# A fixed merge of four lanes' work, written out as 1843 letters, in place of a greedy choice

## The chip, the cores and the metric

One core of one Trainium2 chip runs the kernel. It has five engines that run side by side, each strictly in its own order: PE (TensorE, the matrix unit), DVE (VectorE), ACT (ScalarE), POOL (GpSimd) and SP (SyncE, which here only issues DMAs). They meet at semaphores. The metric is device time in microseconds (us) from start to end of the program. Lower is better.

## The reference

Four transformer layers are applied one after another to `x` of shape (4, 512, 128), four batch rows of 512 tokens. A second input `ctx_1024` has 77 tokens per row. In short:

```python
def _L0(x, cond, ctx):                     # 16 heads of 8
    x_norm = _ln(x, norm1_w) * (1 + sc_msa) + sh_msa
    x = x + g_msa * self_attention(rope(q), rope(k), v, block mask) @ attn_out_W
    x = x + g_x * cross_attention(ln(x) @ cq_W, ctx @ ck_W, ctx @ cv_W) @ co_W
    return x + g_mlp * (gelu(ln(x) @ mlp_W1 + b1) @ mlp_W2 + b2)
def _L1(x, anchor, ctx):                   # a single-head look-up, then 3 experts under a router
    evidence = softmax(q @ k.T) @ v
    combined = [ln(x), evidence, anchor]
    routed = sum_e(router_probs_e * (silu(combined @ e_w1) @ e_w2))
    return x + sigmoid(silu(combined @ gate_w1) @ gate_w2) * (routed @ out_w)
def _L2(x, ctx, t):                        # cross attention of 16 heads
def _L3(x, c, ctx):                        # self attention, cross attention, MLP, as in L0
```

Every row passes through two self attentions (512 keys), three cross attentions (77 keys), the experts and two MLPs.

## The kernel before, in words

Each batch row is a **lane** (0 to 3). Nearly all its data stays on the chip. The work is cut into 1843 **steps** such as `(lane, "exp", attention, head group, pair)`. The table `STEPS` says which engines a step uses: `"exp": ("pe", "act")` is matmuls on PE and then one activation on ACT that reads their result. For every engine the order of its instructions is simply the order of the steps in one list, `PLAN`, so this one list settles all five queues.

The steps that the text below speaks of:

- `max` (L1562 for self, L1568 for cross attention): PE makes two banks of scores, DVE takes their row maxima (L1334 with the mask of layer 0, L1337 for layer 3, L1339 for cross attention). `max_parts` (POOL, L983 to L986), `max_t` (PE L1574, DVE L1348) and `max_rows` (a DMA of SP, `qs<-mrow`) carry the maxima of a head group back into the operand.
- `exp` (PE L1589 with L1594 for layer 0, L1599 for layer 3, L1601 for cross attention; ACT L1085): scores again, now less their maxima, and the exponential of 1024 columns into `pr`.
- `pv` (PE L1619) multiplies the probabilities by the values, and `pv_out` (ACT L1089) takes the result out. `heads_t` (PE L1627, DVE L1354, L1358), `attn_t` (PE L1634, ACT L1093) and `attn_out` (PE L1644, DVE L1362) end an attention, one right upon the other.
- `ln_stats`, `ln_rstd`, `ln_norm`, `ln_t` (DVE L1276 to L1281, POOL L972, DVE L1289, PE L1516 with ACT L1056): the norm ahead of each part. `rope` is PE L1523 with DVE L1305 to L1308, `parts` DVE L1317 with POOL L991, L992, and `mask_q` DVE L1181, L1183.
- `mlp_h`, `mlp_acc` (L1725, L1730, ACT L1144), `expert_h`, `route` (L1678, L1679, L1712, ACT L1120): MLP and experts.

PSUM has seven banks in `bank` and one for `pv`. `max` and `exp` take two neighbouring banks each and hold them until DVE or ACT has read them. At most two `max` pairs and two `exp` pairs may be under way.

Every lane has five **streams**: its chain, and for an open attention its rows, max, exp and pv. A further stream holds the setup tables. Within a stream the order is fixed. Which stream goes next is decided by `Order.merge`. It keeps a clock for every engine from the table `HOLDS` (us that a step holds an engine), gives each stream's first step the time at which it could start, subtracts tuned numbers (`EAGER`, `URGE`, `OWN`, `FAIR`) and takes the smallest. `run` also writes down `FILL`: where PE would stand idle for over 2 us before the first `pv`, matmuls on a tile of ones are put in (L1743), which compute nothing.

Of the kernel before, what the change touches and what calls it, by code (L numbers as in the profile page):

```python
# [17 lines left out]

# [16 lines left out]
LANES = 4  # L35
# [165 lines left out]
def sequence(s):  # L201
# [10 lines left out]
HOLDS = {"mods": (4.15, 1.5), "mask_q": (1.8,), "mask_swap": (.8,), "mask_t": (.43, .43), "bias_rows": (4., .56), "anchors_": (7., .4), "e2_t": (.6, .6), "e2_out": (1., .7),  # L212
         "ln_stats": (1.45,), "ln_rstd": (1.05,), "ln_norm": (1.07,), "ctx_stats": (2.,), "ln_t": (.44, .7),
         "ctx_norm": (2.5,), "rope": (.86, .82), "part1": (.56,), "parts": (.74, 2.1), "v": (.89, .6), "ctx_t": (.25, .7),
         "ctx_k": (.8, .8), "gate_cols": (.3,), "ctx_v": (.88, 1.9), "gates": (.4, .5), "ctx_split": (1.62,), "max_parts": (1.1,),
         "max_t": (.09, .22), "pv": (.86,), "pv_out": (.5,), "heads_t": (.44, .8), "attn_t": (.44, .5), "attn_out": (.89, .65),
         "proj": (.86, .6), "bias": (1.3,), "mlp_h": (.86, .6), "mlp_acc": (.86,), "mlp_out": (.6,), "mlp_add": (.44, .65), "l1_scores": (.9, .6),
         "l1_exp": (1.25,), "l1_probs": (.6,), "l1_probs_t": (.45, .5), "l1_evidence": (.87, .55), "router": (1.7, .6), "router_exp": (.25,),
         "router_probs": (.5,), "probs_t": (.44, .47), "gate_h": (1.72, .6), "expert_h": (1.72, .6), "weigh": (1.05, 1.26), "gate": (.86, .55),
         "route": (1.74,), "routed": (.65,), "l1_add": (.44, .67), "load": (.8,), "store": (.4,), "part1_out": (.4,), "parts_out": (.85,), "stack": (.42,),  # L220
         "ctx_out": (1.2,), "ctx_stack": (.8,), "max_rows": (.8,)}
# [18 lines left out]
OWN = {"rows": (0.01293, -0.02153, 0.72796, -0.06036, 0.04158),  # L240
       "max": (0.06623, -0.14477, 0.64026, 0.0023, 0.27266),
       "exp": (0.11445, 0.10996, 0.16247, 0.00804, 0.52722),
       "pv": (-0.42342, -0.01241, 0.13311, -0.24504, 0.18239)}
SAME = 0.00436
CLOSING, CORE_PHASE = ("attn_out", "mlp_add", "l1_add"), {0: 0, 1: 1, 2: 4, 3: 5, 4: 6}
FAIR, CAP = 0.0017697, 52.10127


class Order:
# [177 lines left out]
    def run(self, item):  # L427
# [40 lines left out]
        if run is not None:  # L468
            self.held = lane if run else None
# [1340 lines left out]
```

## Time and profile before

| | |
|---|---|
| median of 3 runs | 919.29 us (917.26 to 920.08) |
| the profiled execution's own time | 922.78 us |
| its span, first to last instruction | 920.6 us, so 2.2 us lie around it |
| busy: PE, DVE, ACT, POOL | 819.0, 639.9, 507.6, 178.7 us |
| granted TensorE clock, mean | 0.942 |

```profile
## 2 busy tenths in 40 slices
PE   7878989997888998899999998998878999999788
PEld 7653323323223234444444434322332232323333
DVE  5868988996868855543453545689888888786532
ACT  0113655654546676673537363267566776876663
POOL 0312012012110222200030323122224021112300
PEclk7977999998989999999999898899999999999989
```

Each digit is one of 40 slices of 23 us; 9 means 90% busy or more. PE is busy nearly everywhere. DVE stands at 8 and 9 in the first third (the maxima of layer 0) and again at 60 to 80% of the span (those of layer 3), and at half in the middle (experts), where PE is full. ACT is never full. PEclk is the clock that TensorE was granted, in tenths.

### The profile page before, as it was taken

Reading aid. Unit: us, or ns where it says so; the run is one execution under the profiler, and the core shown is the slowest. Engines: PE = TensorE matmul, PEld = TensorE weight load, DVE = VectorE, ACT = ScalarE, POOL = GpSimd, SP = SyncE. Lnnn points to the kernel's source line nnn. Section 1 sums busy time; section 2 is a strip of 40 time slices with the busy share of each in tenths; the row PEclk is TensorE's granted clock in tenths of the full one; section 3 lists DMA queues with packets and bytes.
Section 4 is the critical chain, followed back from the end, with each engine's and each line's share of the span. In section 5 each row is a group of like instructions: output and inputs, shape, how many; then the busy total and the mean of one; then the engine's idle time right before and its main releaser. Section 6 shows DMA issues by size and latency. Waiting matters only on the chain.

```text
span 920.6 us, 16312 instructions
## 1 busy us (share of the span) xinstructions
PE 819.0 (89%) x5802; PEld 336.4 (37%) x5802; DVE 639.9 (70%) x1661; ACT 507.6 (55%) x671; POOL 178.7 (19%) x444
## 2 busy tenths in 40 slices
PE   7878989997888998899999998998878999999788
PEld 7653323323223234444444434322332232323333
DVE  5868988996868855543453545689888888786532
ACT  0113655654546676673537363267566776876663
POOL 0312012012110222200030323122224021112300
PEclk7977999998989999999999898899999999999989
DMA  9153112212331302000020217014325041212301
GB/s 326 67 138 70 40 49 84 54 53 70 73 88 36 73 3 73 3 7 0 1 70 8 69 42 172 3 41 113 69 59 134 28 100 32 70 42 60 72 3 35
DMA packets 69603, 58.22 MB, mean 63 GB/s; under 512 B 23479, under 2 KB 66563, under 8 KB 69252
## 3 DMA queue, kind: packets, MB, share of 16 engines
q1 hardware_dynamic: 68200, 55.27, 23.5%
q10 hardware_dynamic: 1324, 1.92, 0.6%
q8 instruction: 47, 0.77, 0.4%
q14 instruction: 32, 0.26, 0.1%
HBM read 31.17 MB, written 24.49 MB: 60 GB/s over the span
## 4 chain that ended last, share of the span: by engine, by line
PE 60%; DVE 20%; ACT 7%; issue 5%; DMA 3%; SPq 1%; POOL 1%; ACTq 0%; DVEq 0%; POOLq 0%
PE pv_bank L1619 13%; DVE bank L1334 7%; PE bank L1562 5%; ACT pr L1085 5%; PE bank L1712 3%; PE bank L1678 3%; DVE mx L1337 3%; PE bank L1725 3%; PE bank L1599 3%; PE bank L1679 3%; PE bank L1730 3%; PE bank L1589 3%; PE bank L1531 2%; DVE mx L1339 2%; PE bank L1644 2%
## 5 line engine op out<-in xcount | busy, mean ns | idle before, releaser
L1085 ACT ACTIVATE pr<-bank 128x1024 f32<-128x1024 f32 (+1 forms) x352 | 340.6, 1023 | 119.6 <-PE bank L1594 78.3
L1334 DVE CUSTOM_DVE_ANT_0 bank<-bank,mask_q 128x512 f32<-128x512 f32 x256 | 169.1, 720 | 29.5 <-PE bank L1562 29.2
L1337 DVE TENSOR_REDUCE mx<-bank 128x2 f32<-128x1024 f32 x128 | 153.0, 1221 | 34.0 <-PE bank L1562 32.7
L1619 PE MATMUL pv_bank<-pr,va 128*32 128x512 f32 x1024 | 137.4, 614 | 0.0
L1562 PE MATMUL bank<-ks,qs 49*128 49x512 bf16 x512 | 96.3, 401 | 25.5 <-issue 8.0
L1339 DVE TENSOR_REDUCE mx<-bank 128x8 f32<-128x616 f32 x96 | 72.9, 793 | 28.0 <-PE bank L1568 27.7
L983 POOL CAST mp<-mx 128x16 bf16<-128x16 f32 x80 | 15.9, 199 | 351.1 <-DVE mx L1334 162.0
L1562 PEld LDWEIGHTS bank<-ks,qs 49*128 49x128 bf16 x512 | 23.6, 94 | 123.7 <-issue 49.3
L1589 PE MATMUL bank<-qs,ks 52*64 52x512 bf16 x512 | 55.2, 421 | 13.8 <-DMA qs<-mrow 8.2
L972 POOL TENSOR_TENSOR rstd<-var,eps_pow 128x4 f32<-128x4 f32 x32 | 32.4, 1014 | 170.1 <-DVE var L1281 169.8
L1362 DVE TENSOR_TENSOR x<-x,bank 128x512 f32<-128x512 f32 x28 | 19.3, 688 | 55.0 <-PE bank L1644 30.8
L1619 PE MATMUL pv_bank<-pr,vac 128*32 128x512 f32 x384 | 53.3, 632 | 0.9 <-ACT pr L1085 0.9
L1599 PE MATMUL bank<-qs,ks 52*128 52x512 bf16 x256 | 48.6, 391 | 5.3 <-ACT pr L1085 2.7
L1594 PE MATMUL bank<-mask_k,identb 64*64 64x512 bf16 x256 | 53.2, 405 | 0.0
L1594 PE MATMUL bank<-mask_s,identb 64*64 64x512 bf16 x256 | 52.3, 405 | 0.0
L1120 ACT ACTIVATE hid<-bank,anchors 128x512 f32<-128x512 f32 x24 | 16.5, 686 | 63.7 <-PE bank L1679 63.7
L1089 ACT ACTIVATE u<-pv_bank 128x512 f32<-128x512 f32 x40 | 23.9, 598 | 48.6 <-PE pv_bank L1619 48.6
L1289 DVE TENSOR_SCALAR xn<-x,mv,rstd 128x128 f32<-128x128 f32 x128 | 38.9, 379 | 11.9 <-POOL rstd L972 11.9
L1056 ACT ACTIVATE xt<-bank,affine 128x512 f32<-128x512 f32 x32 | 24.9, 778 | 38.3 <-PE bank L1516 38.3
L1601 PE MATMUL bank<-qs,ksc 52*77 52x512 bf16 x192 | 36.1, 409 | 7.8 <-ACT pr L1085 5.5
L1589 PEld LDWEIGHTS bank<-qs,ks 52*64 52x64 bf16 x512 | 15.1, 108 | 65.6 <-ACT pr L1085 26.0
L1348 DVE COPY mrow<-bank 48x128 bf16<-48x128 bf16 x80 | 16.7, 210 | 27.4 <-PE bank L1574 26.5
(224 smaller groups left out, 1272.7 us busy)
## 6 DMA issues: line engine op xcount, KB each, us to landing
qs<-q_parts SPq DMA_DIRECT2D x80, 192.0 KB, 4.3
q_parts<-xn SPq DMA_DIRECT2D x20, 384.0 KB, 2.6
ks<-k_parts SPq DMA_DIRECT2D x64, 96.0 KB, 2.7
q_parts<-xn SPq DMA_DIRECT2D x20, 256.0 KB, 2.2
k_parts<-u SPq DMA_DIRECT2D x8, 384.0 KB, 2.6
q_parts<-u SPq DMA_DIRECT2D x20, 128.0 KB, 2.1
qs<-mrow SPq DMA_DIRECT2D x160, 6.0 KB
late<-late_w SPq DMA_DIRECT2D x1, 2432.0 KB, 18.2
```

The source lines that it names most:

```text
L972: pool.tensor_tensor(rstd[s][:, :], var[s][:, :], eps_pow[:, 0:1].to_broadcast([P, TB]), ALU.pow).then_inc(pool_done, 1)
L1085: act.activation(pr[0:K, at:at + 2, :], pair(k)[0:K, :, :], ACT.Exp, scale=SCALE).then_inc(act_done, 1)
L1289: ins = dve.tensor_scalar(xn[s][:, t, :], x[s][:, t, :], mv[s][:, t, 0:1], rstd[s][:, t:t + 1], ALU.subtract, ALU.mult)
L1334: ins = dve.tensor_tensor_reduce(b[:, e, :], b[:, e, :], mask_q[:, qb, :], 1.0, -3e38, ALU.add, ALU.max, dst[:, e, g, qb:qb + 1])
L1337: dve.tensor_reduce(dst[:, :, g, qb], b[:, :, :], AX.X, ALU.max).then_inc(dve_done, 1)
L1339: dve.tensor_reduce(dst[:, :, :, 2 * p:2 * p + 2], b[:, :, 0:4 * NK].rearrange("p e (g t n) -> p e g t n", g=2, t=2), AX.X, ALU.max).then_ ...
L1562: ins = pe.matmul(b[:, e, :], qs[s][r:r + MROW, g, qb * P:(qb + 1) * P], ks[s][r:r + MROW, g, :], start=True, stop=True)
L1589: pe.matmul(b[HALF * c:HALF * (c + 1), e, :], ks[s][r:r + ROWS, g, kb * P + HALF * c:kb * P + HALF * (c + 1)], qs[s][r:r + ROWS, g, :], st ...
L1594: ins = pe.matmul(b[HALF * c:HALF * (c + 1), e, :], identb[r:r + HALF, r:r + HALF], m[r:r + HALF, kb, :], start=False, stop=True)
L1599: ins = pe.matmul(b[:, e, :], ks[s][r:r + ROWS, g, kb * P:(kb + 1) * P], qs[s][r:r + ROWS, g, :], start=True, stop=True)
L1601: ins = pe.matmul(b[0:NK, e, :], ksc[s][r:r + ROWS, g, :], qs[s][r:r + ROWS, g, :], start=True, stop=True)
L1619: ins = pe.matmul(b[32 * j:32 * j + 32, :], w, pr[:, n + j, :], start=(hg % 2 == 0 and kb == 0), stop=(hg % 2 == 1 and kb == last), skip_g ...
```

## The change

The greedy choice in `merge` goes, with its tuned numbers. In its place stands a string `MERGE` of 1843 letters in which letter n names the stream whose next step is taken: `a` to `d` are the chains of the four lanes, `e` the tables, and `f` to `u` the rows, max, exp and pv streams of lanes 0 to 3. The streams themselves, the steps and the code of every step stay as they were. `HOLDS` and the other tables of durations get new values; they no longer decide the order, but still decide which PSUM bank a step takes and where filling matmuls go.

```diff
-HOLDS = {"mods": (4.15, 1.5), "mask_q": (1.8,), "mask_swap": (.8,), "mask_t": (.43, .43), ...
+HOLDS = {"mods": (4.04, 2.6), "mask_q": (1.89,), "mask_swap": (0.9,), "mask_t": (0.224, 0.334), ...
...
-TILE_HOLDS = {"max": (.28, .77), "exp": (.215, .95)}
+TILE_HOLDS = {"max": (.154, .71), "exp": (.235, .91)}
...
-LINK = {"pe": .35, "act": .22, "dve": .2, "pool": .15, "sp": 0.}
+LINK = {"pe": .215, "act": .2, "dve": .18, "pool": .11, "sp": .05}
...
-SWITCH = .1
+SWITCH = .096
+MERGE = ("aaeaacedaaaacacaaabacaecaaaacaaccaecaeeebccedecceceggegggggagceafgaefcfcegggcchaaghgahghgaagihfgfihbhacfhaabccggihgcghig"
...
-TABLE_LOAD, TABLE_KEPT = 1.3, -5.46541
...
+TABLE_LOAD = 1.3
...
     def merge(self, chains):
-        streams = [{"chain": chain, "rows": [], "max": [], "exp": [], "pv": []} for chain in chains]
...
-                    key = at[0] - EAGER[name] - URGE[lane][phase[lane] if name == "chain" else CORE_PHASE[items[0][2]] if name != "tables" else 0] - min(FAIR * max(0, left[lane] - min(left)), CAP)
...
-                    if best is None or key < best[0]:
-                        best = key, items
...
-            item = best[1].pop(0)
+
+        streams = [deque(items) for items in chains + [tables()]] + [deque() for _ in range(4 * LANES)]
+        for letter in MERGE:
+            n = ord(letter) - ord("a")
+            self.marks(streams, n, True)
+            item = streams[n].popleft()
             self.run(item)
...
+            self.marks(streams, n, False)
```

Three places show what moves. Lines of the kernel after are 12 lower than those of before from L802 on (`exp` of cross attention is L1601 before and L1589 after).

PE from the first matmuls on, before: L1434 is the modulation, L1516 a norm's transposes, L1523 rope, L1743 filling matmuls, L1442 the mask's transposes, L1562 the first `max`.

```order
L1434 MATMUL bank<-cond,pr 128x4 x19
L1743 MATMUL pv_bank<-ones 128x128 x22
L1516 MATMUL bank<-early,xn 128x128 x4
L1523 MATMUL bank<-xt,early 128x512
L1523 MATMUL bank<-xt,w_rot 128x512
L1743 MATMUL pv_bank<-ones 128x128 x6
L1516 MATMUL bank<-early,xn 128x128 x4
L1523 MATMUL bank<-xt,early 128x512
L1523 MATMUL bank<-xt,w_rot 128x512
L1743 MATMUL pv_bank<-ones 128x128 x23
L1442 MATMUL bank<-identb,mask_q 128x128 x12
```

The same place after, where L1422, L1504, L1511, L1731 and L1430 are those lines:

```order
L1422 MATMUL bank<-cond,pr 128x4 x19
L1504 MATMUL bank<-early,xn 128x128 x4
L1511 MATMUL bank<-xt,early 128x512
L1511 MATMUL bank<-xt,w_rot 128x512
L1511 MATMUL bank<-xt,early 128x512
L1511 MATMUL bank<-xt,w_rot 128x512
L1731 MATMUL pv_bank<-ones 128x128 x21
L1504 MATMUL bank<-early,xn 128x128 x4
L1511 MATMUL bank<-xt,early 128x512
L1511 MATMUL bank<-xt,w_rot 128x512
L1430 MATMUL bank<-identb,mask_q 128x128 x16
```

Lane 0's four ropes now stand together, before lane 2's norm. Of 56 filling matmuls 21 are left. The second rope of lane 2 (row 26 before) and `anchors_` (row 29) stood behind the first four matmuls of `max`; after, they stand ahead of the first `max`.

DVE at the same place, before, from lane 0's first rope (L1305 to L1308) to the last subtraction of its keys' parts (L1317 `hid<-hid,u`); L1289 is a norm, L1236 to L1245 statistics of the context.

```order
L1305 TENSOR_TENSOR hid<-bank,cos 128x512
L1307 TENSOR_TENSOR hid<-bank,sin 128x512
L1308 TENSOR_TENSOR hid<-hid 128x512
L1289 TENSOR_SCALAR xn<-x,mv,rstd 128x128 x4
L1317 TENSOR_TENSOR hid<-hid,xn 128x512
L1236 BN_STATS cstats<-cx 77x6
L1237 BN_AGGR cmv<-cstats 77x2
```

After:

```order
L1293 TENSOR_TENSOR hid<-bank,cos 128x512
L1295 TENSOR_TENSOR hid<-bank,sin 128x512
L1296 TENSOR_TENSOR hid<-hid 128x512
L1264 BN_STATS stats<-x 128x6 x4
L1267 BN_AGGR mv<-stats 128x2 x4
L1269 TENSOR_SCALAR var<-mv 128x4
L1305 TENSOR_TENSOR hid<-hid,xn 128x512
L1293 TENSOR_TENSOR hid<-bank,cos 128x512
L1277 TENSOR_SCALAR xn<-x,mv,rstd 128x128 x4
L1295 TENSOR_TENSOR hid<-bank,sin 128x512
L1296 TENSOR_TENSOR hid<-hid 128x512
L1169 TENSOR_SCALAR mask_q<-qs 128x2048
```

The context statistics of lane 2 leave this stretch, and the mask comes into it.

PE late in the program, in the cross attention of layer 3 (L1601 `exp`, two matmuls a step, so x4 is two steps in a row; L1627, L1634, L1644 close the attention of another lane), before:

```order
L1601 MATMUL bank<-qs,ksc 77x512 x4
L1627 MATMUL bank<-early,u 128x128 x4
L1601 MATMUL bank<-qs,ksc 77x512 x2
L1634 MATMUL bank<-early,xn 128x128 x4
L1601 MATMUL bank<-qs,ksc 77x512 x2
L1619 MATMUL pv_bank<-pr,vac 32x512 x4
L1644 MATMUL bank<-early,xt 128x128 x4
L1619 MATMUL pv_bank<-pr,vac 32x512 x4
L1601 MATMUL bank<-qs,ksc 77x512 x4
L1627 MATMUL bank<-early,u 128x128 x4
L1601 MATMUL bank<-qs,ksc 77x512 x4
```

After, with L1589 for `exp`, L1607 for `pv`, L1556 for `max`, L1562 for `max_t`, L1615, L1622 and L1632 for the closing steps:

```order
L1607 MATMUL pv_bank<-pr,vac 32x512 x4
L1615 MATMUL bank<-early,u 128x128 x4
L1556 MATMUL bank<-ksc,qs 128x77 x8
L1589 MATMUL bank<-qs,ksc 77x512 x2
L1622 MATMUL bank<-early,xn 128x128 x4
L1562 MATMUL bank<-identb,mp 72x128
L1589 MATMUL bank<-qs,ksc 77x512 x4
L1632 MATMUL bank<-early,xt 128x128 x4
L1589 MATMUL bank<-qs,ksc 77x512 x2
L1607 MATMUL pv_bank<-pr,vac 32x512 x4
L1562 MATMUL bank<-identb,mp 72x128
L1607 MATMUL pv_bank<-pr,vac 32x512 x4
```

The `max` steps of the next lane, which stood in a block behind, are now strewn between, and more stands between one closing step and the next. Over the whole order PE's instructions fall into 1675 rows where they fell into 1594, and ACT's order has 24 table loads (ACT_TABLE_LOAD) where it had 18.

## Rows read from the trace of the kernel before

**Rows 1.** Busy us (count) of each engine by stretch of the span, and granted clock

```profile
0.00:80.00 80.00, 62.29 (x359) 47.94 (x359) 58.16 (x202) 8.83 (x13) 14.16 (x21) 0.80 0.49 153
80.00:240.00 160.00, 143.15 (x1262) 50.23 (x1258) 136.63 (x428) 90.63 (x135) 24.80 (x60) 0.94 0.23 60
240.00:400.00 160.00, 141.62 (x1290) 52.69 (x1289) 109.94 (x339) 100.62 (x126) 31.45 (x99) 0.97 0.21 50
400.00:560.00 160.00, 155.23 (x730) 72.97 (x730) 73.42 (x229) 79.92 (x130) 30.78 (x58) 0.96 0.16 38
560.00:720.00 160.00, 138.07 (x934) 47.19 (x933) 130.66 (x214) 90.13 (x106) 40.00 (x105) 0.95 0.32 76
720.00:880.00 160.00, 144.39 (x1104) 50.53 (x1104) 120.98 (x218) 117.04 (x137) 35.49 (x99) 0.96 0.24 58
880.00:920.60 40.60, 34.20 (x140) 14.90 (x132) 10.12 (x37) 20.43 (x28) 2.02 (x2) 0.96 0.07 20
```

**Rows 2.** Waits of PE after 80 us: who for whom, us, times, longest

```profile
PE bank L1627 <- ACT u L1089: 8.0, 17, 1.2
PE bank L1589 <- DMA qs<-mrow: 7.1, 5, 3.3
PE bank L1634 <- DVE xn L1358: 5.5, 13, 0.7
PE bank L1601 <- ACT pr L1085: 5.5, 13, 1.0
PE bank L1562 <- ACT pr L1085: 5.1, 13, 0.9
```

**Rows 3.** Timeline of ACT, late in the program: start, length, [idle before <-releaser]

```profile
865.34 0.60 ACT L1089 ACTIVATE u<-pv_bank 128x512 f32<-128x512 f32 x1 [1.83 <-PE pv_bank L1619]
865.83 3.74 ACT L1085 ACTIVATE pr<-bank 77x1024 f32<-77x1024 f32 x4
```

**Rows 4.** Timeline of PE at the same place

```profile
867.90 0.41 PE L1601 MATMUL bank<-qs,ksc 52*77 52x512 bf16 x2 [0.50 <-ACT pr L1085]
```

**Rows 5.** Timeline of DVE in the opening

```profile
27.85 0.29 DVE L1236 BATCH_NORM_STATS2 cstats<-cx 77x6 f32<-77x128 f32 x1 [2.32 <-DMA cmask<-mask_BxS_bf]
...
33.86 0.28 DVE L1236 BATCH_NORM_STATS2 cstats<-cx 77x6 f32<-77x128 f32 x1
...
36.91 0.69 DVE L1305 TENSOR_TENSOR hid<-bank,cos 128x512 f32<-128x512 f32 x1
...
40.24 0.69 DVE L1317 TENSOR_TENSOR hid<-hid,u 128x512 f32<-128x512 f32 x1
40.85 1.22 DVE L1181 TENSOR_SCALAR mask_q<-qs 128x2048 bf16<-128x2048 uint8 x1
...
54.24 0.70 DVE L1334 CUSTOM_DVE_ANT_0 bank<-bank,mask_q 128x512 f32<-128x512 f32 x1 [4.69 <-PE bank L1562]
```

**Rows 6.** Timeline of POOL and of PE in the opening

```profile
72.40 0.20 POOL L983 CAST mp<-mx 128x16 bf16<-128x16 f32 x1 [21.41 <-DVE mx L1334]
...
53.60 1.04 PE L1562 MATMUL bank<-ks,qs 49*128 49x512 bf16 x4 [4.64 <-issue]
...
78.23 0.64 PE L1589 MATMUL bank<-qs,ks 52*64 52x512 bf16 x4 [1.11 <-DMA qs<-mrow]
```

**Rows 7.** Timeline of PE where nothing is waited for

```profile
616.51 0.39 PE L1562 MATMUL bank<-ks,qs 49*128 49x512 bf16 x2
616.83 1.07 PE L1619 MATMUL pv_bank<-pr,va 128*32 128x512 f32 x8
617.83 0.61 PE L1599 MATMUL bank<-qs,ks 52*128 52x512 bf16 x4
618.37 1.07 PE L1619 MATMUL pv_bank<-pr,va 128*32 128x512 f32 x8
```

**Rows 8.** Timeline of ACT around a table load

```profile
440.84 1.28 ACT L1144 ACT_TABLE_LOAD   x1 [1.93 <-PE bank L1725]
442.14 1.27 ACT L1144 ACTIVATE hid<-bank,early 128x512 f32<-128x512 f32 x2
```

More of the change, by code:

```diff
@@ L19 @@
+from collections import deque
 from contextlib import ExitStack
@@ L209 @@
 RESIDUAL = {1: ("attn_out", 0), 2: ("attn_out", 1), 3: ("mlp_add", 0), 4: ("l1_add",), 5: ("attn_out", 2), 6: ("attn_out", 3), 7: ("attn_out", 4)}
[L212 to L221, printed above, removed]
@@ L273, in holds @@
         kind = item[1]
+        if kind == "parts_out":
+            return HOLDS[kind][item[3]:][:1]
+        if kind == "route":
+            return HOLDS[kind][item[2] > 0:][:1]
         return TILE.get((kind, item[2]), TILE_HOLDS[kind]) if kind in TILE_HOLDS else HOLDS[kind]
@@ L451, in run @@
             self.free[engine] = now
-            landing = LANDED.get(kind, 0.) if engine == "sp" else 0.
-            self.end[engine, item] = now + (landing[item[3]][item[4]] if kind == "stack" else landing)
+            self.end[engine, item] = self.landed(item, now) if engine == "sp" else now
         self.steps.append(item)
@@ new lines, in marks @@
+    def marks(self, streams, n, take):
+        stream = streams[n]
+        while stream and stream[0][0] in ("take", "give", "core") and (take or stream[0][0] != "take"):
+            what, name = stream.popleft()
+            if what == "take":
+                if name in self.taken:
+                    raise RuntimeError(f"{name} is in use")
+                self.taken[name] = n
+            elif what == "give":
+                del self.taken[name]
+            else:
+                s, a = name
+                rows, max_, exp, pv = (streams[LANES + 1 + 4 * n + i] for i in range(4))
+                max_ += [(s, "max", a, hg, p) for hg in range(HG) for p in range(pairs(a))]
+                rows += [(s, kind, a, hg) for hg in range(HG) for kind in ("max_parts", "max_t", "max_rows")]
+                exp += [(s, "exp", a, hg, p) for hg in range(HG) for p in range(pairs(a))]
+                for hg in range(HG):
+                    pv += [(s, "pv", a, hg, kb) for kb in range(pairs(a) // 2)]
+                    pv += [(s, "pv_out", a, hg // 2)] if hg % 2 else []
@@ L534, in merge @@
                 del self.taken[f"keys{item[3]}"]
+            self.marks(streams, n, False)
+        if any(streams):
+            raise RuntimeError("steps are left")
+        return self.steps, (self.bank, self.bank_after), (self.pv_bank, self.pv_after), self.fill
 SIMPLE = {"e2_out", "gates", "ctx_k", "ctx_v", "ctx_split", "ctx_out", "ln_rstd", "ln_norm",
```

101 lines of the change are left out of this document (35 added, 66 removed), and 3 rows, old and new, of the table URGE.

## The prediction

> **What bounds the kernel now.** I read the stretches of the span first, with every engine's busy time and the clock [rows 1]. PE is busy 62.29 us of the first 80 and 756.7 of the 840.6 behind them (the six later rows added), so it stands idle 17.7 and 83.9 us. No other engine comes near over the whole. DVE does in two stretches: 136.63 of 160 us from 80 to 240 us (masked maxima of layer 0) and 130.66 of 160 from 560 to 720 us (maxima of layer 3), which is 85% and 82%. In the middle DVE is at 73.42 of 160 and PE at 155.23, so there PE's work alone sets the time. PE is the bound, then, with DVE close behind in 320 of 920 us. What a new order can give back is PE's idle time, and no more of it than DVE leaves free.
>
> Next I read who ends PE's idle time [rows 2]. No single wait is large: the five largest lines make 31.2 us in 61 waits, 0.5 us each, and some thirty smaller lines follow. ACT, DVE and a small DMA release it by turns, and the longest wait is 3.3 us. So PE does not wait for a late engine but for one result that it asked for a moment too early. The timeline shows the pattern once: ACT is idle for 1.83 us until 865.34, then runs four exponentials without a break, 3.74 us, 0.94 each [rows 3], and PE waits 0.50 us for one of them [rows 4]. The same engine is starved and then late, because PE's steps for it came in a bunch. This can be cured by order alone.
>
> **The change part by part.** No step is added or removed save filling matmuls. Durations therefore stay, and each term is about waits.
>
> *Opening.* In the chain up to the first `exp`, DVE waits for the context's mask until 27.85 us [rows 5] in both orders, as the context statistics still stand ahead of the first rope. The seven microseconds by which PE reaches rope earlier (22 fillers gone) are therefore worth nothing. Behind it, from the first rope to the last subtraction of lane 0's keys, DVE before runs one norm, one context statistic (33.86 to 36.91, 3.05 us) and one row statistic; after, one norm, one row statistic of 1.4 and the mask, 1.22 and 0.6 for a copy. That subtraction, at 40.24 before [rows 5], comes about 1.1 us earlier. POOL, two DMAs and the stacking follow as before, so the first `max`, at 53.60 [rows 6], comes at 52.5. More lies behind it. Before, the rope of lane 2 and `anchors_` stand between the `max` steps of the first head group, so that eight steps of 1.29 us, 10.3 us of work, take DVE from 54.24 [rows 5] until 72.40, when POOL gets its input [rows 6]: 18.2 us. After, they stand ahead of the first `max`, in the 4.64 us in which PE was idle. What is left between is one copy of about 0.4 us, so the group takes some 11 us and `exp` can begin 8 us earlier than at 78.23. Not all of it reaches the end: DVE has the same work to do from there to 240 us and was nearly full, and its own idle time that goes is the 4.69 us of [rows 5] and some 3 us inside the group, of which work moved forward fills most. I take 6 us, with 4 and 8 as ends. The 35 fillers fewer cost nothing in themselves; if the clock falls for lack of them, PE has spare time there (17.7 us).
>
> *Body.* I counted in the whole order of PE's steps the spots where one is asked for soon behind its source: runs of two or more `exp` (99 before, 45 after), runs of two or more `max` (96, 43), `heads_t` at most three steps behind its last `pv` (28, 13), `attn_t` at most two behind `heads_t` (13, 7), `attn_out` at most two behind `attn_t` (16, 5), `max_t` at most four behind its last `max` (21, 3). Together 273 fall to 116, by 57%. From below, I price this with the five largest lines of the waits: 0.57 x 31.2 = 18 us. From above, with all of PE's idle time behind 80 us: 0.57 x 83.9 = 48 us. The thirty lines left out of the first are of the same kinds, only shorter, while a part of the second is DVE being full. I take 36, nearer to the upper end, since the larger row counts every wait. What is late next is DVE in its two full stretches: at 85% it allows about 24 and 29 us to go there, more than I ask for.
>
> *Switches of tile shape.* Spreading has a price. A run of two `exp` on one shape takes 617.83 to 618.37, 0.54 us; one step by itself, with another shape behind it, 616.51 to 616.83, 0.32 us [rows 7]. Splitting a pair costs 0.10 us. PE's sequence changes between the shapes of `max` and `exp`, of masked `exp`, `pv`, `weigh` and the rest 781 times before and 844 times after: 63 x 0.10 = 6.3 us, all on PE, the bound. The Trainium skill (TensorEngine Tiling (Array Packing), Key Properties) says that changing the tiling mode drains TensorE. By that rule too the new order is dearer; this case's trace agrees, with the 0.10 us.
>
> *Table loads.* ACT gets 24 where it had 18. One takes 1.28 us, and the activation behind it starts 1.30 us after it [rows 8], so six cost ACT 7.7 us. ACT is busy 507.6 of 920.6 us, so most lies beside PE's work, but such a load delays the MLP's or the experts' first result. From 0 to 7.7 us on the path; I take 2, since other lanes' steps can stand ahead of the waiting matmul on PE. The Trainium skill (ScalarE: Activation LUTs, What ACT_TABLE_LOAD costs) puts a switch of sets at 2.66 us with a drain. By its figure six would take ACT 16 us, an estimate from that page; the trace shows no such drain, and the sum goes by the rows.
>
> *Sum.* -6 - 36 + 6.3 + 2 = -33.7 us, against this execution's own 922.78 us: 889.1. That execution lies 3.5 us over the median of the runs, 919.29, so the median after should be 885.6; I say 886. With all terms at their good ends, -8 - 48 + 6.3 + 0 = -49.7, it is 870; with all at their bad ends, -4 - 18 + 6.3 + 7.7 = -8, it is 911.
>
> **The rivals.**
>
> *A. DVE keeps its stretches.* If DVE's own queue, not the order, holds PE from 80 to 240 and from 560 to 720 us, nothing goes there. The idle time outside them is 83.9 - 16.9 - 21.9 = 45.1 us [rows 1], and 57% of it is 26. With 8 of added cost and an opening that DVE swallows too, -18: 901. For it speaks the 85%; against it that PE waits at least as much for ACT (ACT's `pr` and `u` in three of the five lines) as for DVE, which appears among them only in the closing chain [rows 2].
>
> *B. The waits are larger than the idle time shows.* Matmuls overlap in the record, so short stalls count as busy, and the clock is 0.94 to 0.97 behind 80 us [rows 1]: 4% of 840 us missing from full speed is some 34 us, part of which falls behind idle stretches. If half of that, 17 us, comes back beside the 36 us, the time is 869. Against it: the clock was also low where PE was full, 0.96 with 155 of 160 us busy, which order does not cure.
>
> *C. Slower: alternation costs and spacing does not pay.* One mechanism: bank pairs. `exp` and `max` now alternate singly, each holding two of seven banks. If a `max` pair that DVE holds for 1.29 us in its full stretches stops the `exp` behind it, PE pays the wait in smaller pieces but as often. Then the body gives 0, the switches cost 6.3, the loads their full 7.7, and the opening gives 4: +10, 929. It decides if the body gives back less than 10 us. The 57% fewer close spots speak against it.
>
> *D. No change.* The new order does its work only in places where another engine sets the end; gain and price cancel within 0.3%, 2.8 us, about what a measurement of this kernel tells from no change. It needs a body term of exactly some 14 less 6, which nothing in the rows favours.
>
> The order itself is certain to be what the letters say, since every queue is built from that one list.
>
> **How the numbers follow.** The forecast gets 0.55, A 0.20, B 0.15, C 0.06, D 0.04. The time is the forecast's, 886. The range takes in A (901) and B (869) and most of the bad end (911), from 865 to 907; outside it remain C, D and the far tail of B. Faster by over 0.3%: forecast, A and B, 0.90. Same: D, 0.04. Slower: C, 0.06. The likeliest's own range is 870 to 911.
>
> **What would show it.** The first `exp` should start near 70 us (forecast 78.23 - 8) and the first `max` near 52.5. PE's idle time behind 80 us should fall from 83.9 to about 50 and the lines on ACT `pr` and `u` to half or less. PE's busy time should rise by some 6 us for switches, if the clock stays. Six more ACT_TABLE_LOAD of 1.28 us should stand in ACT's rows. DVE's busy time should stay at 640, its share rising to about 72%. The first `exp` at 78 us or later would make the opening wrong; PE idle time of 70 us or more with DVE at 85% in the same stretches would be A; a clock of 0.97 or more B; waits as many and as long as before C.

## The result and the profile after

| | before | after |
|---|---|---|
| median of 4 runs each, one chip | 919.68 us (917.26 to 924.17) | 834.0 us (833.43 to 834.59) |
| ratio, 95% interval | | 0.9063 (0.9028 to 0.9099) |
| the profiled execution's own time, span | 922.78, 920.6 us | 834.59, 832.8 us |
| first `max`, first `exp` | 53.60, 78.23 us | 56.74, 74.58 us |
| PE idle behind 80 us | 83.9 us | 25.7 us |
| PE busy behind 80 us | 756.7 us | 727.0 us |
| mean granted clock | 0.942 | 0.961 |

The change saves 9.4%, 86 us. The forecast was 886 us with 865 to 907 as its range: the direction was right, the size 2.5 times too small, and the time lies 31 us below the range. Two executions of the experiments below came out slow for no reason in the kernel (one of six of e18, 3601.8 us, and the profiled one of e20, 839.55 us), so medians and ratios leave them out and e20's profile is not used.

The stretches of after, which answer to [rows 1]: us from and to, then length, PE, PEld, DVE, ACT and POOL busy (count), granted clock, DMA share, GB/s.

```profile
0.00:80.00 80.00, 61.17 (x296) 43.50 (x296) 58.75 (x201) 10.00 (x16) 13.22 (x21) 0.73 0.57 169
80.00:240.00 160.00, 156.22 (x1418) 51.86 (x1417) 153.19 (x491) 102.93 (x144) 28.78 (x67) 0.98 0.25 63
240.00:400.00 160.00, 156.95 (x1284) 64.28 (x1281) 104.44 (x324) 111.17 (x147) 29.82 (x94) 0.99 0.17 41
400.00:560.00 160.00, 158.50 (x829) 69.56 (x827) 101.53 (x241) 90.09 (x130) 40.55 (x88) 0.99 0.23 59
560.00:720.00 160.00, 153.68 (x1144) 52.12 (x1144) 147.67 (x248) 127.20 (x145) 38.95 (x101) 0.99 0.29 76
720.00:832.80 112.80, 101.69 (x775) 42.14 (x771) 67.03 (x159) 78.92 (x96) 26.45 (x74) 0.98 0.22 58
```

PE is busy 156 to 159 of 160 us in the three stretches from 80 to 560 us. It was 143 and 142 in the first two of these before. In the stretch from 80 to 240 us DVE stands at 153.19 of 160, 96%, where it had 136.63, and PE ends 1418 matmuls there in place of 1262. DVE, the engine that I had allowed to be nearly full at 85%, had ten points more to give.

Who ends PE's idle time behind 80 us, in us, times, longest; it answers to [rows 2]:

```profile
PE bank L1577 <- DVE mx L1322: 1.5, 4, 0.7
PE bank L1550 <- DVE mx L1325: 1.5, 3, 0.6
PE bank L1587 <- DVE mx L1325: 1.5, 5, 0.4
PE bank L1589 <- DMA qs<-mrow: 1.3, 3, 0.6
```

The largest line holds 1.5 us where it held 8.0. All lines of this view added by the engine that released PE: ACT 35.7 us before and 5.4 after, DVE 21.8 and 11.0, DMA 11.8 and 1.3, POOL 2.5 and nothing. So 30 of the 36 us of waits for ACT went, and of what is left DVE is the larger part.

**Where the 88 us of the two profiled executions lie.** The span is 87.8 us shorter: 58.2 of it is idle time of PE behind 80 us (83.9 - 25.7), 29.7 is PE's own busy time there (756.7 - 727.0), although the matmuls of the steps are the same. The second part is mostly the clock. The trace's record of the granted clock has PE at 1.2 GHz for 76.0 us behind 80 us before and for 22.3 after. What that costs is seen in the timeline of PE before, near the end, where the same eight matmuls run at either level:

```profile
878.36 1.25 PE L1601 MATMUL bank<-qs,ksc 52*77 52x512 bf16 x4
879.54 1.89 PE L1619 MATMUL pv_bank<-pr,vac 128*32 128x512 f32 x8
881.36 1.16 PE L1644 MATMUL bank<-early,xt 128*128 128x128 f32 x8
882.44 1.06 PE L1619 MATMUL pv_bank<-pr,vac 128*32 128x512 f32 x8
```

1.89 us at 1.2 GHz, 1.06 at 2.4: 0.83 of 1.89 us, 44%, is lost. The two matmuls of a rope in before lose half (L1523, 2.07 us at 54.56 us, 1.02 at 33.89). 53.7 us fewer at the lower level are then 24 to 27 us of the 29.7. The 3 to 6 us left are not separated; short stalls that the record counts as busy are one candidate.

### The profile page after: what moved, and what is told of

Same layout as the page of the kernel before. It is cut to its first block, busy times and chain, and to the rows that moved or that the text cites. A ratio compares the mean times of both kernels' runs of the same rounds, so it can differ in the third digit from the quotient of the medians.

```text
span 832.8 us, 16163 instructions
## 1 busy us (share of the span) xinstructions
PE 788.2 (95%) x5732; PEld 323.5 (39%) x5732; DVE 632.6 (76%) x1661; ACT 520.3 (62%) x677; POOL 177.8 (21%) x444
## 4 chain that ended last, share of the span: by engine, by line
PE 70%; DVE 15%; issue 5%; ACT 4%; DMA 3%; POOL 1%; SPq 0%; DVEq 0%; POOLq 0%; ACTq 0%
PE pv_bank L1607 15%; PE bank L1550 7%; DVE bank L1322 4%; PE bank L1577 4%; DVE mx L1325 4%; PE bank L1666 3%; PE bank L1718 3%; PE bank L1587 3%; PE bank L1667 3%; PE bank L1713 3%; PE bank L1700 3%; PE bank L1519 3%; PE bank L1582 3%; ACT pr L1073 2%; PE bank L1589 2%
## 5 line engine op out<-in xcount | busy, mean ns | idle before, releaser
L1073 ACT ACTIVATE pr<-bank 128x1024 f32<-128x1024 f32 (+1 forms) x352 | 346.4, 1022 | 95.9 <-PE bank L1582 62.3
L1607 PE MATMUL pv_bank<-pr,va 128*32 128x512 f32 x1024 | 137.0, 610 | 0.4 <-ACT pr L1073 0.2
L1550 PE MATMUL bank<-ks,qs 49*128 49x512 bf16 x512 | 99.7, 396 | 9.2 <-DVE mx L1322 4.1
L1550 PEld LDWEIGHTS bank<-ks,qs 49*128 49x128 bf16 x512 | 25.0, 93 | 112.8 <-issue 31.5
L1577 PE MATMUL bank<-qs,ks 52*64 52x512 bf16 x512 | 52.9, 403 | 3.8 <-DMA qs<-mrow 1.7
L1582 PE MATMUL bank<-mask_k,identb 64*64 64x512 bf16 x256 | 50.7, 385 | 0.0
L1607 PE MATMUL pv_bank<-pr,vac 128*32 128x512 f32 x384 | 50.5, 612 | 0.2
L1582 PE MATMUL bank<-mask_s,identb 64*64 64x512 bf16 x256 | 49.7, 385 | 0.0
L1277 DVE TENSOR_SCALAR xn<-x,mv,rstd 128x128 f32<-128x128 f32 x128 | 36.5, 348 | 5.7 <-POOL rstd L960 5.4
L1589 PE MATMUL bank<-qs,ksc 52*77 52x512 bf16 x192 | 36.7, 396 | 3.5 <-DMA qs<-mrow 1.3
L1322 DVE DVE_READ_ACCUMULATOR2_ANT mx<- 128x1 f32 x256 | 35.9, 140 | 0.0
L1607 PEld LDWEIGHTS pv_bank<-pr,va 128*32 128x32 f32 x1024 | 20.6, 108 | 38.0 <-issue 29.0
## 6 DMA issues: line engine op xcount, KB each, us to landing
late<-late_w SPq DMA_DIRECT2D x1, 2432.0 KB, 18.2
```

Of the source, the lines that this page charges most:

```text
L1073: act.activation(pr[0:K, at:at + 2, :], pair(k)[0:K, :, :], ACT.Exp, scale=SCALE).then_inc(act_done, 1)
L1277: ins = dve.tensor_scalar(xn[s][:, t, :], x[s][:, t, :], mv[s][:, t, 0:1], rstd[s][:, t:t + 1], ALU.subtract, ALU.mult)
L1322: ins = dve.tensor_tensor_reduce(b[:, e, :], b[:, e, :], mask_q[:, qb, :], 1.0, -3e38, ALU.add, ALU.max, dst[:, e, g, qb:qb + 1])
L1550: ins = pe.matmul(b[:, e, :], qs[s][r:r + MROW, g, qb * P:(qb + 1) * P], ks[s][r:r + MROW, g, :], start=True, stop=True)
L1577: pe.matmul(b[HALF * c:HALF * (c + 1), e, :], ks[s][r:r + ROWS, g, kb * P + HALF * c:kb * P + HALF * (c + 1)], qs[s][r:r + ROWS, g, :], st ...
L1582: ins = pe.matmul(b[HALF * c:HALF * (c + 1), e, :], identb[r:r + HALF, r:r + HALF], m[r:r + HALF, kb, :], start=False, stop=True)
```

## The experiments

Each kernel was timed beside before on its own chip; the ratio is to that. "Idle" and "busy" are PE's behind 80 us, from its stretches as above; "1.2 GHz" is the time behind 80 us at the lower level in the clock's record. These three are from one profiled execution of each kernel.

| kernel | median us | ratio (95%) | idle | busy | 1.2 GHz |
|---|---|---|---|---|---|
| before | 919.7 | | 83.9 | 756.7 | 76.0 |
| after | 834.0 | 0.906 (0.903-0.910) | 25.7 | 727.0 | 22.3 |
| e1_new_order_old_tables | 833.4 | 0.908 (0.906-0.911) | 31.9 | 721.7 | 14.2 |
| e2_old_order_new_tables | 925.5 | 1.007 (1.004-1.011) | 83.3 | 760.4 | 89.4 |
| e3_greedy_new_durations | 1035.0 | 1.130 (1.125-1.135) | 155.0 | 804.1 | 215.0 |
| e5_local_only | 978.2 | 1.066 (1.061-1.072) | 118.2 | 776.9 | 122.9 |
| e6_new_first_half | 881.2 | 0.960 (0.955-0.965) | 53.5 | 745.6 | 58.4 |
| e8_paired_again | 868.4 | 0.946 (0.940-0.952) | 56.1 | 730.1 | 28.5 |
| e9_split_before | 949.6 | 1.035 (1.028-1.042) | 94.4 | 778.9 | 112.2 |
| e10_after_jittered | 889.6 | 0.968 (0.963-0.973) | 63.8 | 742.7 | 42.8 |
| e11_search_old_durations | 855.4 | 0.931 (0.927-0.935) | 45.5 | 727.2 | 27.3 |
| e13_search_new_durations | 832.7 | 0.906 (0.901-0.912) | 30.6 | 723.0 | 17.1 |
| e14_search_on_and_fill | 836.4 | 0.911 (0.906-0.915) | 31.3 | 724.8 | 22.2 |
| e15_after_no_filling | 829.9 | 0.904 (0.901-0.908) | 26.1 | 720.3 | 9.1 |
| e16_before_opening_filled | 924.3 | 1.008 (1.005-1.011) | 83.2 | 760.0 | 76.6 |
| e17_own_order_filled | 831.9 | 0.906 (0.902-0.910) | 29.9 | 715.4 | 9.1 |
| e4_more_filling | 825.7 | 0.901 (0.897-0.904) | 26.5 | 712.7 | 0.6 |
| e20_late_filling | 826.1 | 0.902 (0.897-0.908) | | | |
| e18_after_beside | 834.6 | 0.908 (0.904-0.913) | 27.5 | 726.5 | 23.6 |
| e19_more_filling_beside | 824.9 | 0.898 (0.894-0.903) | 26.0 | 719.3 | 8.0 |

**Order or tables.** The change does two things: a new order, and new tables that still choose banks and fillings.

```diff
 # e1: tables of durations of before, letters of after
-HOLDS = {"mods": (4.04, 2.6), "mask_q": (1.89,), ...
+HOLDS = {"mods": (4.15, 1.5), "mask_q": (1.8,), ...
...
 # e2: after with the order of before written out in letters
-MERGE = ("aaeaacedaaaacacaaabacaeca...
+MERGE = ("aecbdeacaacaaaacaaaccaaaa...
```

> The 1843 letters of the changed kernel, but with the old tables of durations, so that the order of every step is the new one and only which PSUM bank a step takes (578 of the steps that take one get another) and the filling matmuls (23 instead of 21) differ. Theory O (the order gives the whole gain, by shorter waits and the clock that they keep up): 834 us, at most 5 us more. Rival T (the new durations matter as well, since they choose a bank that is really free): 845 us or more.

> The order of the kernel before, step for step, written as letters, with the new tables, so that only banks and filling matmuls (67 instead of 56) differ from before. Theory O: 919 us, within 5. Rival T: at least 10 us less than before, 909 or lower.

e1 is 833.4 us, after's time, and e2 925.5, 0.7% slower than before. The whole gain is the order. Which bank a step takes, the other thing that the tables decide, is worth nothing that can be measured with the new order.

**Where in the order.** e6 takes the first half of the list of steps in after's order and the second in before's; e5 keeps before's blocks of 40 steps and puts only the steps inside each block in after's order.

```diff
 # e6, from letter 914 of after
-adcadbbbbccbabccccbccaacckakjc...
+adcadbaabbabccccccbcaacbbcckkc...
...
 # e5, from the first letter of before
-aecbdeacaacaaaacaaaccaaaa...
+aaeaacedaaaacacaaabacaeca...
```

> The first 921 of the steps of before in the new order, the rest as before. If the gain is spread evenly over the program, as PE's idle time before was, half of it comes: 875 us, within 10. If it comes from one stretch (DVE's full first third, or the last third), the time is near 840 or near 915.

> The order of the kernel before is cut into 46 blocks of 40 steps; each block keeps its steps, and only inside a block do they stand in the new order. Of the 273 close spots counted before and 116 after, it has 163. Theory L (the gain is in which step stands next to which, within some 20 places): 70% of it comes, 834 + 26 = 860 us, within 12. Rival M (the gain is in the course of the four lanes against each other over hundreds of steps): 895 us or more.

Half of the order gave somewhat under half of the gain, 4.0% of 9.4%: it lies in both halves of the program. e5, at 978 us, refuted theory L (860 us). It lies in the range of M (895 us or more), but a missing gain would leave it near 919; that it is slower than before neither of the two explains. It has 163 close spots (as the prediction counted them) against before's 273, moves every step by less than 40 places, and is 6.6% slower. Its idle time is 118.2 us. The count of spots was in doubt from here. (Its limits are steps in between: "at most three steps behind" is at most three other steps of PE between the two. Read so, the orders give its 273 and 116.)

**Are the close spots the cause?** e8 puts them back into after (228 of them) with 110 moves of at most three of PE's steps. e9 splits them in before (165 left). e10 moves 110 single `exp` or `max` steps of after by one to three of PE's steps at random, with the count of spots (121) kept. PE's rows of after and of e10 at one of these places (L1550 a `max`, L1607 a `pv`, L1577 and L1582 an `exp`):

```order
L1475 MATMUL bank<-early,hid 128x128 x2
L1550 MATMUL bank<-ks,qs 128x512 x2
L1607 MATMUL pv_bank<-pr,va 32x512 x4
L1577 MATMUL bank<-qs,ks 64x512 x4
```

```order
L1475 MATMUL bank<-early,hid 128x128 x2
L1607 MATMUL pv_bank<-pr,va 32x512 x4
L1550 MATMUL bank<-ks,qs 128x512 x2
L1577 MATMUL bank<-qs,ks 64x512 x4
```

One `max` has gone behind one `pv`. In letters, e8 and e9:

```diff
 # e8, from letter 74 of after
-gggcchaaghgahgh...
+gggcchhaaggahgh...
...
 # e9, from letter 56 of before
-ccgecggeebggeegeggff...
+ccgecgegebgegegeggff...
```

> The new order, in which single exp and max steps on PE are put behind the next one of their kind, moved by at most three PE steps, until there are as many runs of two or more as before (102 and 96, where the new order has 45 and 43). All else, the closing steps and table loads too, stays new. Changes of tile shape fall from 844 to 785. Theory P (these runs are what PE waited for, all close spots alike): 112 of 157 spots are back, so 0.71 of the gain goes, 834 + 61 = 895 us. Rival Q (a run of two is free, as there are two pairs of banks for each kind, and costs less than a change of shape): 828 to 840 us.

> The order before, in which runs of two exp or max on PE are split by the one PE step behind them, until there are as few as in the new order (45 and 43). Changes of tile shape rise from 781 to 882. Table loads and closing steps stay as before. Theory P: 919 - 59 = 860 us. Rival Q: no gain and 101 changes of shape at 0.10 us, 925 to 930 us.

> The order of after with 110 single steps (tiles of exp or max) moved by one to three places among TensorE's steps, chosen at random and so that close spots (121) and switches of tile shape (849) stay near those of after. Theory 'fit' (what counts is that each step stands where its inputs have just come; a random move of three places spoils that whatever pair it makes): about the 34 us that the 110 moves cost which paired steps again, so 860 us, 850 to 880, with PE's idle time behind 80 us near 50 us. Rival 'pairs' (it is the two close steps of one kind that cost): within 10 us of after, below 844.

e8: +34 us, about halfway between both theories. e9: not 59 us faster but 3.5% slower, and slower than the rival's 925 to 930 us too. e10 settles it: with the spots nearly unchanged, random moves cost 55 us, more than the pairs did. (As a `max` is a step of DVE too, they change DVE's order in 70 places, and ACT has two table loads more.) Its stretches of 80 to 240 and 560 to 720 us, and PE's waits:

```profile
80.00:240.00 160.00, 148.38 (x1311) 48.87 (x1309) 145.87 (x466) 94.94 (x136) 26.26 (x61) 0.96 0.23 56
560.00:720.00 160.00, 143.05 (x1073) 50.05 (x1071) 141.09 (x246) 114.98 (x133) 43.94 (x109) 1.00 0.30 79
```

```profile
PE pv_bank L1607 <- ACT pr L1073: 8.0, 10, 2.8
PE bank L1550 <- ACT pr L1073: 7.6, 12, 1.2
PE bank L1587 <- ACT pr L1073: 5.4, 9, 1.0
PE bank L1577 <- ACT pr L1073: 3.5, 5, 1.1
PE bank L1577 <- DVE mx L1322: 2.4, 6, 0.7
PE bank L1587 <- DVE mx L1325: 2.3, 5, 0.6
```

From the same work and nearly the same places, the waits of `max` and `exp` for ACT `pr` are back at 7.6, 5.4 and 3.5 us, the kind and size of [rows 2]. A `max` or an `exp` needs a bank that an earlier `exp` on ACT must have emptied. The largest line, 8.0 us, is another kind: a `pv` that waits for the probabilities that ACT is still writing. One place too early and PE stands for it. By the engine that ends the wait, ACT has 30.4 us in e10 and DVE 21.4, where after has 5.4 and 11.0. Runs of one kind are not needed for that. Whether a run in itself costs anything no run separates, since e8's 110 moves change exact places too.

**Search or durations.** e3 keeps the greedy choice of before, its tuned numbers too, and gives it the new tables. e11 and e13 are orders found by a search of my own that moves single letters, begun at before's order; e11 judges by the old durations, e13 by the new.

```diff
 # e3: before with after's durations
-HOLDS = {"mods": (4.15, 1.5), "mask_q": (1.8,), ...
+HOLDS = {"mods": (4.04, 2.6), "mask_q": (1.89,), ...
...
 # e11, from the first letter of before
-aecbdeacaacaaaacaaaccaaaa...
+acaeacabeeaacaaadacaaeaae...
...
 # e13, from the first letter of before
-aecbdeacaacaaaacaaaccaaaa...
+aaeaaecabaaaeaadaaaaeeaea...
```

> The greedy choice with its old tuned numbers, but the new durations: both order and banks differ from before. If better durations alone were what the greedy choice lacked, it comes near 834, say below 870. Theory O, in which the gain is in the arrangement found for each step: no better than 900, and possibly slower than before, since the tuned numbers were made for the old durations.

> An order found by a search of my own that moves single letters, begun at before's order, which judges an order by the OLD durations (those of before's tables). Banks and fillers are chosen by the new tables. Close spots 125, switches 818. Theory 'search' (moving letters is the gain, the durations are a detail): 830 to 860 us. Rival 'durations' (a search tuned to wrong durations puts steps where their inputs are not ready): no better than before, 900 to 1000 us, as the greedy choice under new durations was.

> The same search of my own, begun at before's order, but judging by the NEW durations (those of after's tables). Close spots 131, switches 818, another opening than after's. Theory 'search under measured durations': the gain of after comes again from another order, 820 to 850 us. Rival 'one lucky order' (after's letters were picked by runs on the chip, the durations only led near it): 850 to 890 us.

e13 comes to 832.7 us, after's time, by another order with another opening (its `mask`, `anchors_` and a rope stand elsewhere). after is no lucky string. e11 comes to 855.4: moving letters is worth 63 us even under the old durations, which refutes the rival that wrong durations make a search useless, and the new durations are worth 23 us on top of that. e3 shows the other side: the same better durations under the greedy choice, whose numbers had been tuned on the old ones, gave 1035 us with 155.0 us of idle time. That the tuned numbers are to blame is not shown: no run tunes them again under the new durations, so how near a greedy choice could come is open.

**The clock and the fillings.** The prediction had no term for the clock. Can it be moved with the order kept? These kernels change only how many filling matmuls (whose result nobody reads) stand in the opening.

```diff
 # e4 and e19: 63 fillings in place of 21
+FILL = {(2, 'ln_t', 0): 45, (0, 'max', 0, 0, 3): 3, (0, 'max', 0, 0, 4): 3, (0, 'max', 0, 0, 5): 3, (0, 'max', 0, 0, 6): 2, (0, 'max', 0, 0, 7): 2, (0, 'exp', 0, 0, 0): 5}
...
 # e15: none
+FILL = {}
...
 # e16: before, 140 in place of 56
+FILL = {(0, 'ln_t', 0): 22, (2, 'ln_t', 0): 12, (1, 'mask_t', 0): 40, (0, 'max', 0, 0, 0): 45, ...
...
 # e17: the order of e13, 81 in place of 17
+FILL = {(1, 'mask_t', 0): 50, (2, 'ln_t', 0): 6, (0, 'max', 0, 0, 2): 4, ...
...
 # e20: the 18 late ones of e4 alone
+FILL = {(0, 'max', 0, 0, 3): 3, (0, 'max', 0, 0, 4): 3, ...
```

> The changed kernel with 63 filling matmuls in the opening in place of 21, in the idle stretches from 32 to 39 us and ahead of the first maxima and the first exp. Theory: the opening gave nothing because PE fell to 1.2 GHz from 36.7 us on for want of work, so that lane 2's norm and ropes took twice as long and delayed the first max to 56.7 us. Then the first max starts by 53 us and the time is 2 to 4 us less, 830 to 832. Rival: DVE's work up to 240 us sets the end of that stretch, and the time stays within 1 us.

> The order of after with all 21 filling matmuls taken out (they stand ahead of the second block's first turn). The clock share of the time is disputed: if the fillings hold the granted clock of what comes behind them, the opening stays longer at 1.2 GHz and the time rises by 3 to 8 us, to 837 to 842; if the fillings as they are do nothing, it stays at 834.

> The order and tables of before, with its waits of the opening filled with matmuls that nothing reads (141 fillings in place of 56: 12 ahead of the second block's first turn, 40 ahead of the mask, 45 ahead of the first maximum, 5, 6, 4 and 6 ahead of four waits up to the first exp). Of before's 76.0 us at 1.2 GHz behind 80 us most lie far from the opening. Theory 'clock of the opening': the 6.8, 6.8 and 10.2 us stretches near 52, 62 and 76 us go, 24 us at some 0.57 us each, minus what the fillings lengthen: 10 us faster, 909 (904 to 914). Rival 'an exact fit counts': fillings shift the opening's steps and the rest is as long: 916 to 922, no gain.

> The order of e13_search_new_durations with its opening filled (81 filling matmuls in place of 17: 50 ahead of the mask, 4, 4, 4, 4, 3, 3 ahead of six maxima, 3 ahead of the first turn of the maxima). Its opening lies 41 us at 1.2 GHz between 32 and 80 us. If filling is worth what it was in e4 (8 us for 42 fillings), 824 us (819 to 829) and so below after; if it is worth nothing, as in e14, 832.

> The same search under the new durations, begun at after's letters (close spots 137, switches 825), with the added filling matmuls of the kernel e4_more_filling in the opening (45 ahead of the second block's first turn, 3, 3, 3, 2, 2 ahead of five maxima, 5 ahead of the first exp). If the durations carry further than after's letters, 805 to 822 us, that is below both after and e4 (825.7); if after already sits where the durations stop to tell, 825 to 840 us.

> after, word for word, run beside the two kernels below on one chip: 834 us (832 to 836).

> The kernel of e4_more_filling beside after on one chip (45 filling matmuls ahead of the second block's first turn, 18 more ahead of five maxima and the first exp). If filling moves the clock term of this order, as e4 against after had it, 8 us less than after, 826; if that difference was one chip against another, within 3 us of after.

> Of those fillings only the 18 late ones (3, 3, 3, 2, 2 ahead of five maxima and 5 ahead of the first exp), none ahead of the second block's first turn. If it is the late ones that hold the clock where the first maxima run: as e19, some 826; if every filling is without effect: as e15 without any, 830; if the 45 early ones carry it: 834 or more.

(e16 has 140 fillings; its text says 141.) Beside each other on one chip, after took 834.63 us, ratio 0.9084 (0.9038 to 0.9131), and the more filled kernel 824.87, 0.8982 (0.8938 to 0.9026): 10 us faster, with intervals just apart. The first comparison had 8. Two stretches of e19:

```profile
0.00:80.00 80.00, 70.37 (x394) 53.79 (x398) 58.93 (x204) 10.37 (x17) 12.68 (x21) 0.79 0.57 169
80.00:240.00 160.00, 155.82 (x1446) 51.09 (x1439) 156.68 (x503) 105.00 (x147) 29.66 (x71) 1.00 0.24 63
```

The clock from 80 to 240 us is 1.00 in place of 0.98, PE's busy time behind 80 us is 719.3 in place of 726.5 in e18, its idle time nearly the same (26.0 and 27.5). The first `exp` starts no earlier (74.82 us, 74.60 in e18), so the gain lies behind the opening. So a clock term can be had by itself: e4 and e19 are faster than before, and e19 than after beside it.

The executions of one kernel show the same. e13's four took 827.11 to 837.81 us at mean clocks of 0.968 to 0.954, e17's six 826.75 to 834.49 us at 0.982 to 0.970. With one order, the clock differs by itself from one execution to the next, and the time goes with it. The last column of the table has this scatter too: e4's 0.6 us is from the shortest of its four (820.99 us; the others 825.00 to 828.46).

But filling is no lever that can be pulled blindly. e20, with the 18 late ones alone, took 826.08 us, 0.9023 (0.8969 to 0.9077), between the two and apart from neither. e15, with no filling, took 829.88, so after's own 21 fillings bring nothing that can be seen, and e19 against e15 is not resolved. e14, from another search with e4's fillings, and e17, with its own, stayed at the time of e13. In e16 filling took the clock of the first 80 us from 0.80 to 0.89 and cost 8 us:

```profile
0.00:80.00 80.00, 74.00 (x487) 63.48 (x489) 54.48 (x190) 8.17 (x12) 13.58 (x21) 0.89 0.51 153
```

```profile
50.31 10.31 PE L1744 MATMUL pv_bank<-ones 128*128 128x128 f32 x90
60.55 0.61 PE L1563 MATMUL bank<-ks,qs 49*128 49x512 bf16 x4
...
81.84 1.60 PE L1744 MATMUL pv_bank<-ones 128*128 128x128 f32 x12
83.37 0.41 PE L1590 MATMUL bank<-qs,ks 52*64 52x512 bf16 x4
```

The 45 fillings ahead of the first `max` (two matmuls each, 10.31 us) ran until 60.62 us, so it came at 60.55 instead of 53.60, 7 us late. DVE got less done there (54.48 us for 58.16), and the first `exp` came at 83.37 us instead of 78.23, right behind its own six fillings. Behind 80 us PE has the busy and idle time of before (760.0 and 83.2 us) and its time at 1.2 GHz (76.6 us). So the fillings stood in the way of steps that DVE was waiting for, and the clock that they raised in the opening brought nothing behind it in the whole: it is a little higher than before's up to 560 us and lower from 560 to 720 (0.90 for 0.95).

## Why the prediction was wrong

**What bounds the kernel.** Right: PE, waiting in many small pieces for results that it asked for a moment too early, ACT's more than any other's. The waits for ACT fell from 35.7 to 5.4 us. That DVE would be next is right too; that 85% is nearly full was not. Nor was the ceiling, that a new order can give back PE's idle time and no more: of the 88 us, 29.7 are PE's own busy time.

**Opening, -6 forecast, nothing given.** One part held: the group of eight maxima now runs on DVE with nothing but a short copy between, from 57.93 us to 68.76, where POOL gets its input:

```profile
57.93 0.69 DVE L1322 CUSTOM_DVE_ANT_0 bank<-bank,mask_q 128x512 f32<-128x512 f32 x1
```

```profile
68.76 0.20 POOL L971 CAST mp<-mx 128x16 bf16<-128x16 f32 x1 [16.32 <-DVE mx L1322]
```

That is 10.8 us against 18.2 in [rows 5, 6], the "some 11" of the text. The step that failed is the arrival: the first `max` came at 56.74, not 52.5, for three reasons. First, DVE's rope waited:

```profile
33.72 1.39 POOL L960 TENSOR_TENSOR rstd<-var,eps_pow 128x4 f32<-128x4 f32 x1 [18.86 <-DVE var L1269]
35.06 0.61 POOL L979 CAST xn<-hid 128x512 bf16<-128x512 f32 x1
35.75 1.15 POOL L980 TENSOR_TENSOR u<-hid,xn 128x512 bf16<-128x512 f32 x1
36.99 0.69 DVE L1293 TENSOR_TENSOR hid<-bank,cos 128x512 f32<-128x512 f32 x1 [2.76 <-issue]
```

The row statistic that I moved on DVE at 1.4 us has a step on POOL, 1.39 us, ahead of the parts. I counted DVE's share and left POOL's queue out; the releaser is inferred here from the end of POOL's row at 36.90. Second, the clock, about which I had said that the 35 fillers fewer cost nothing in themselves. PE stood for 6.19 us, its clock fell, and the ropes ran at half the speed:

```profile
38.85 1.09 PE L1504 MATMUL bank<-early,xn 128*128 128x128 f32 x4 [6.19 <-DVE xn L1277]
40.90 2.05 PE L1511 MATMUL bank<-xt,early 128*128 128x512 f32 x2 [0.96 <-ACT xt L1044]
...
48.96 1.12 PE L1511 MATMUL bank<-xt,early 128*128 128x512 f32 x2
49.92 1.62 PE L1446 MATMUL bank<-cond,pr 128*128 128x4 f32 x14
...
53.88 2.08 PE L1511 MATMUL bank<-xt,w_rot 128*128 128x512 f32 x2
55.75 1.06 PE L1457 MATMUL bank<-early,qs 128*128 128x128 f32 x4
56.74 0.82 PE L1550 MATMUL bank<-ks,qs 49*128 49x512 bf16 x4
```

2.05 us for 1.12. Third, the work moved ahead of the first `max` is larger than the 4.64 us of idle time that I put it in. The rope of lane 2, `anchors_` and an `e2_t` take PE from 48.96 to 56.74 us without a stop. Some 6.3 us of these 7.8 would remain at full clock, an estimate that halves the 2.86 us behind 53.88, which ran at 1.2 GHz. The first `exp` came 3.65 us earlier in the end (74.58), and no more of the work: at 80 us PE had ended 42 of its steps against 41 before, at 85 us 47 in both, at 90 us 54 against 56. By 240 us it is 311 against 280, which is the gain of the body.

**Body, -36 forecast, -58 measured.** This term was too small by 22 us, and its upper end, 48, was passed. Two reasons of it fell. The count of close spots said 57% of the waits would go; 69% of the idle time went (58.2 of 83.9), and e5, e9 and e10 show that the count does not tell the time at all. That the count pointed the right way here was chance. And the restraint that DVE allows only 24 and 29 us in its two stretches never had to hold, as DVE went to 96% and 92% there.

**Clock, no term forecast, -24 to -27 measured.** This is most of the 31 us by which the time lies below the range. The body's 22 us more would have left it too: without the clock's part the time would be some 858 to 861. I had the row (0.94 to 0.97 behind 80 us) and its price, 34 us for the way to full speed, and put half of it into rival B at 0.15, with the reason that the clock was also low where PE was full. The reason was wrong: that stretch went from 0.96 to 0.99 as well. e10 shows the two belong together: moves of steps alone raised the idle time by 38.1 us, the time at 1.2 GHz by 20.5 and PE's busy time by 15.7, of which about half of 20.5 is the clock's. Over all kernels of the table, less idle time goes with less time at the lower level (25 to 32 us with 0.6 to 24; 83 to 118 with 76 to 123), so an order that removes waits is paid twice. Idle time alone does not set it: after, e15 and e4 have 26 us of idle time and 22.3, 9.1 and 0.6 us at 1.2 GHz.

**Switches of tile shape, +6.3 forecast, not seen.** after has 63 more than before, but with the clock in between that says little. e8 has 59 fewer than after and should be busy 5.9 us less; it is busy 3.1 us more, with 6.2 us more at 1.2 GHz, which is worth 3.1. Nothing is left for the switches, unless its short stalls hide them. e9 has 101 more than before and is busy 22.2 us more, of which 16 to 18 go with 36.2 us more at 1.2 GHz; 4 to 6 are left, about half of the 10.1 that 0.10 us each would make. The 0.10 us of [rows 7] is seen for a pair (the single step there is a `max`; single `exp` steps between two `pv` in after take the same 0.31 to 0.32 us), but does not add up over the program. The Trainium skill (TensorEngine Tiling (Array Packing), Key Properties) says that a change of the tiling mode drains TensorE. The pair agrees with it, and no run here isolates what it costs over the whole program.

**Table loads, +2 forecast.** There are 24 of 1.283 us each, as forecast. ACT's busy time is 520.3 us in place of 507.6; 7.7 of these 12.7 us are the six loads. The waits of PE for ACT of all kinds are 5.4 us, which bounds what they cost PE directly; no run separates it.

**The rivals.** A fell with DVE at 96%. B named the mechanism and was sized at 869, 35 us too high: its clock part, 17 us, and its body part, 36, were both too small. Its sign, a clock of 0.97 or more, was missed by the mean over the span, 0.961, and met by every stretch behind 80 us, 0.98 to 0.99; the 34 us had been worked out from those. C and D had no support. Forecast and rival B took the body term from one number, so an error there moved both, and the range, which came from them, was too narrow on that side.

## What to carry to other kernels

Where PE sets the time and its waits are many and short, give the idle time as the upper bound of a new order, not a share of it by a count of patterns, and add the clock as a term of its own: here half of the time at 1.2 GHz that goes with the waits. In such a merge the exact place counts: 110 moves of at most three of PE's places, in a list of 1843 steps, cost 4 to 7%, and patching an order by a rule (e5, e9) made it slower than leaving it. A search under measured durations finds the order again from another start; the one greedy rule tried here, with numbers tuned on other durations, was 13% slower with the new ones.

## What the runs showed that I had not expected

DVE can run at 96% of a stretch of 160 us (153.19), and at 98% in e19 (156.68), with PE at 97% beside it. Of the granted clock: in its body after still has short pieces at 1.2 GHz, from 371.2, 477.1, 569.2 and 787.7 us. Around the first of them no row shows PE waiting, and two matmuls of one line take 1.91 us and then, at 2.4 GHz, 1.02:

```profile
370.93 1.79 PE L1666 MATMUL bank<-xt,late 128*128 128x512 f32 x2
372.51 1.91 PE L1667 MATMUL bank<-evt,late 128*128 128x512 f32 x2
374.22 1.25 PE L1666 MATMUL bank<-xt,late 128*128 128x512 f32 x2
375.30 1.02 PE L1667 MATMUL bank<-evt,late 128*128 128x512 f32 x2
```

e15 has one such piece in its body, e19 two and e4, the same kernel as e19, none, all with the same order of steps. Part of this is scatter between executions. Why filling in the opening changes the clock hundreds of microseconds later at all, and why it gained time in after's order and not in e13's and e14's, stays open.
